# A sorted expert FFN that adds the residual and does the layer norm per sorted tile, with 38 unread products in three waits of TensorE

### What does this kernel compute?

```python
def _layernorm(x, axis=-1, eps=1e-05):
    m = jnp.mean(x, axis=axis, keepdims=True)
    v = jnp.var(x, axis=axis, keepdims=True)
    return (x - m) / jnp.sqrt(v + eps)

def _L2_ffn_ref(x, W1, b1, W2, b2, Wr, br):       # E, D, H = 8, 128, 512
    routing_probs = jax.nn.softmax(x @ Wr + br, axis=-1)
    indices = jnp.argmax(routing_probs, axis=-1)
    out = jnp.zeros_like(x)
    for i in range(8):
        mask = (indices == i).astype(x.dtype)[..., None]
        h = jax.nn.relu((x * mask) @ W1[i] + b1[i])
        out = out + (h @ W2[i] + b2[i])
    return out

x = _layernorm(x + _L2_ffn_ref(x, ...), axis=-1)
```

### What was edited?

1. `l2_switch`, tile loop: b1 is no longer a product. It lies in sbuf repeated over all partitions (a 2 MB load in `l2_perceiver`, from rows written to device memory in `l2_linear_attention`), and VectorE adds it where it takes `up`'s result out of psum. The relu moves behind the transposes, on ScalarE.
2. The residual is added per sorted tile (for the first four tiles by a product with the identity, for the others by VectorE), and VectorE and GpSimd do the layer norm per sorted tile, in pairs, ahead of the scatter. The final loads write X directly.
3. The two tiles of this core are picked inside the stage, from X, and their transposes are made from them; `take_slots` is empty.
4. The clearing of the sorted array moves to `l2_perceiver`; the subtraction for the mask products moves from GpSimd to VectorE; the transposes of group 1 stand behind tile 3; the sums and the rounding of the ternary weights of a later stage are spread differently.
5. 8, 6 and 24 products of 512 columns that nobody reads are put on TensorE: behind the routing products, behind the counting products, and behind the last tile.

```diff
+                def idle_products(many):
+                    for _ in range(many):
+                        pe.matmul(bank(3), k.ident16[:, :], k.c16[:, 0:4 * P], start=True, stop=True)
...
-                pe.wait_ge(S["absum"], 1)
-                pe.matmul(ps[1][:, 3, 0:3], w["ones"], ternary.absum[:, :], start=True, stop=True).then_inc(S["total"], 1)
-
+
+                idle_products(8)
                 pe.wait_ge(S["onehot"], 1)
...
+                idle_products(6)
                 pe.wait_ge(S["map"], 1)
...
-                    pe.matmul(bank(n % 2), XsT[:, n * P:(n + 1) * P], W1[:, bass.ds(e * FF, FF)], start=True, stop=False)
-                    pe.matmul(bank(n % 2), k.ones16[0:3, :], rows[:, bass.ds(e * FF, FF)], start=False,
+                    pe.matmul(bank(n % 2), XsT[:, n * P:(n + 1) * P], W1[:, bass.ds(e * FF, FF)], start=True,
                               stop=True).then_inc(S["h_ps"], 1)
...
+                    if n < GROUP:
+                        pe.matmul(out, XsT[:, n * P:(n + 1) * P], w["ident"], start=False, stop=False)
...
                 for n in range(TILES + 2):
-                    if n % GROUP == 2 and n // GROUP + 1 < LOADS:
+                    if n % GROUP == 2 and 2 <= n // GROUP + 1 < LOADS:
                         turn_x(n // GROUP + 1)
                     if n < TILES:
                         up(n)
...
+                    if n == GROUP - 1:
+                        turn_x(1)
+                pe.wait_ge(S["hT"], TILES)
+                idle_products(24)
                 for u, (j, a, b) in enumerate(UNITS):
-                    pe.wait_ge(S["x_tok"], u + 1)
+                    pe.wait_ge(S[f"fetched{u}"], 16)
...
+                for n in range(TILES + 4):       # VectorE
+                    if n < TILES:
+                        dve.wait_ge(S["h_ps"], n + 1)
+                        if n >= 2:
+                            dve.wait_ge(S["hT_ps"], n - 1)
+                        dve.tensor_tensor(h[:, n % 2, :], bank(n % 2), b1[:, bass.ds(chosen[n] * FF, FF)],
+                                          ALU.add).then_inc(S["h"], 1)
+                    if n % 2 == 0 and n >= 4:
+                        dve.wait_ge(S["ln_rs"], pair_of(n - 4) + 1)
+                        for m in (n - 5, n - 4):
+                            if m >= 0:
+                                dve.tensor_scalar(ys[:, m, :], y[:, ring(m), :], st[:, ring(m), 6:7], st[:, ring(m), 9:10],
+                                                  ALU.subtract, ALU.mult).then_inc(S["y_sb"], 1)
+                    m = n - 3
+                    if 0 <= m < TILES:
+                        dve.wait_ge(S["y_in"], m + 1)
+                        taken = c.mark(dve.bn_stats(st[:, ring(m), 0:6], y[:, ring(m), :]))
...
+                    m = n - 2
+                    if 0 <= m < TILES:
+                        dve.wait_ge(S["y_ps"], m + 1)
+                        out, product = y[:, ring(m), :], bank(4 + m % 2)[:, 0:D]
+                        if m < GROUP:
+                            dve.tensor_copy(out, product).then_inc(S["y_in"], 1)
+                        else:
+                            dve.wait_ge(S[f"x{m // GROUP}"], 16)
+                            dve.tensor_tensor(out, product, Xs[:, m, 0:D], ALU.add).then_inc(S["y_in"], 1)
+                    m = n - 3
+                    if 0 <= m < TILES:
+                        c.wait(taken)
+                        c.link(dve.bn_aggr(st[:, ring(m), 6:8], st[:, ring(m), 0:6]))
+                        dve.tensor_scalar(st[:, ring(m), 8:9], st[:, ring(m), 7:8], EPS, None, ALU.add).then_inc(S["ln_var"], 1)
...
-                pool.wait_ge(S["zeroed"], 16)     # GpSimd
-                pool.wait_ge(S["ids"], 3)
+                pool.wait_ge(k.zeros_written, 16)
+                pool.wait_ge(S["ids"], 2)
...
+                for n in range(0, TILES + 2, 2):
+                    if n < TILES:
+                        pool.wait_ge(S["ln_var"], n + 1)
+                        a, b = ring(n - 1) if n else ring(n), ring(n) + 1
+                        pool.tensor_tensor(st[:, a:b, 9], st[:, a:b, 8], k.half[:, 0:b - a], ALU.pow).then_inc(S["ln_rs"], 1)
+                    for m in (n - 1, n):
+                        if 0 <= m < TILES:
+                            scatter(m)
```

More of the change, by code:

```diff
@@ L592, in take_slots @@
 def take_slots(k):
[L594 to L613, removed]
+    assert k.slots_taken
 def store_slots(k):
@@ L1947 @@
 class ExpertRows:
-    N_B1, N = E * FC, E * FC + E
-    ROUNDS = ((0, 16, 4), (16, 32, 0), (32, 40, 4))
     def __init__(self, k, S):
         self.k, self.S = k, S
-        k.expert_rows = self.rows = k.group["L1"][:, :].bitcast(BF16)[0:3, 0:self.N * P]
-        at = self.N * P // 2
+        k.expert_rows = self.rows = k.group["L1"][:, :].bitcast(BF16)[0:3, 0:E * P]
+        k.b1_rows = k.nc.dram_tensor("b1_rows", [E * FC, P], F32, kind="Internal").ap()
+        k.b1_written, k.b1_loaded, k.zeros_written = k.sem("b1_written"), k.sem("b1_loaded"), k.sem("zeros_written")
+        self.b1 = k.tmp("b1_turned", [E * FC, P])
         self.others = k.tmp("others_b1", [P, E, FC * E + 1])
@@ L1984, in scalar @@
         act.activation(self.rest[:, :], k.psum[:, 6, 0:E], ACT.Identity, bias=self.b2[:, :], scale=1.0).then_inc(S["rest"], 1)
[L1985 to L1999, removed]
+        act.wait_ge(S["rows_ps"], 1)
+        act.activation(self.rows[:, :].rearrange("p (b n) -> p b n", n=4 * P), k.psum[0:3, 4:6, :], ACT.Copy).then_inc(S["rows"], 1)
     def tensor(self, pe):
-        k, S = self.k, self.S
+        k, S, w = self.k, self.S, self.k.w
         W2 = k.group["L2w2"]
-        pe.wait_ge(S["b1_parts"], 1)
-        self.turn(pe, 0)
-        self.turn(pe, 1)
+        pe.transpose(k.psum[0:E * FC, 0, 0:P], w["b1"], w["ident"]).then_inc(S["b1_ps"], 1)
         k.have(pe, "L2w1", "L2w2")
         pe.wait_ge(S["others_b1"], 1)
-        pe.wait_ge(S["rows"], 1)
         for e in range(E):
@@ L2015, in tensor, with sync @@
         pe.wait_ge(S["rest_parts"], 1)
[L2016 to L2027, removed]
+        for e in range(E):
+            ins = pe.matmul(k.psum[0:3, 4 + e // 4, (e % 4) * P:(e % 4 + 1) * P], self.parts[:, e, :],
+                            k.ident16[:, :], start=True, stop=True)
+        ins.then_inc(S["rows_ps"], 1)
+        pe.wait_ge(S["b1_turned"], 1)
+        pe.wait_ge(S["rows"], 1)
+    def sync(self, sp):
+        sp.wait_ge(self.S["b1_turned"], 1)
+        sp.dma_start(self.k.b1_rows, self.b1[:, :]).then_inc(self.k.b1_written, 16)
     def split_rest(self, pool):
-        S, out, left = self.S, self.parts[:, self.N_B1:self.N, :], self.left[:, self.N_B1:self.N]
+        S, out, left = self.S, self.parts[:, :, :], self.left[:, :]
         pool.wait_ge(S["rest"], 1)
@@ L2266, in _, with __init__ @@
                 tail.gpsimd(pool)
+class SortedRows:
+    TOKENS = 2 * T
+    TILES = (TOKENS + E * (P - 1)) // P
+    ROW = D + 4
+    def __init__(self, k):
+        k.sorted = self
+        self.dram = k.nc.dram_tensor("switch_sorted_x", [self.TILES * P, self.ROW], F32, kind="Internal").ap()
+        self.rows = k.group["L1wo"][:, 0:self.TILES * self.ROW].rearrange("p (t n) -> p t n", n=self.ROW)
+        self.ids = self.rows[:, :, D].bitcast(I32)
 def l2_perceiver(k, io):
@@ L2300, in l2_perceiver @@
         rs = [k.tmp(f"rs{j}", [P, 2]) for j in L]
-        pT = [k.group["L1wi"][:, j * T:(j + 1) * T] for j in L]
+        pT = [k.group["L1"][:, T + j * T:T + (j + 1) * T] for j in L]
+        sorted_zero = SortedRows(k)
         pTc = [k.tmp(f"pTc{j}", [CTX, P]) for j in L]
@@ L2317, in l2_perceiver, with _ @@
         with nc.Block(no_gpsimd_drain=True) as block:
+            @block.sync
+            def _(sp):
+                sp.dma_start(k.group["L1wi"][:, :], rep(k.b1_rows.rearrange("a n -> (a n)"), 0, P)).then_inc(k.b1_loaded, 16)
+                sp.wait_ge(S["blank"], 2)
+                sp.dma_start(sorted_zero.dram.rearrange("(t p) n -> p t n", p=P), sorted_zero.rows).then_inc(k.zeros_written, 16)
             @block.tensor
@@ L2551, in _ @@
                     pool.tensor_tensor(css[j][:, :], css[j][:, :], k.half[0:CTX, 0:2], ALU.pow).then_inc(S["inv_c"], 1)
+                pool.memset(sorted_zero.rows, 0.0).then_inc(S["blank"], 1)
+                pool.wait_ge(S["blank"], 1)
+                pool.iota(sorted_zero.ids, [[P, SortedRows.TILES]], base=SortedRows.TOKENS, channel_multiplier=1).then_inc(S["blank"], 1)
                 tail.gpsimd(pool)
@@ L2562, in l2_switch @@
     NB = len(L) * NT
-    TILES = (len(L) * T + E * (P - 1)) // P
+    TILES, ROW = SortedRows.TILES, SortedRows.ROW
+    assert NB * P == SortedRows.TOKENS
     GROUP = 4
     LOADS = -(-TILES // GROUP)
[L2566 to L2569, removed]
+    RING = 6
+    rest_rows = k.expert_rows
+    S = k.signals("k128 absum total mean logits less exp onehot count slots map iota x_high x_low onto "
```

(110 more changed lines are left out.)

61 lines of the change are left out of this document (19 added, 42 removed).

### What did one profiled run look like?

One profiled execution on the slowest core, in us unless ns is written; L12 is line 12 of the kernel. 1 busy time (PEld: TensorE's weight loads), 2 busy tenths in 40 slices (PEclk: granted clock), 3 DMA queues, 4 the chain that ended last, 5 costly groups with the idle time before them and its releaser, 6 DMA issues. The chain is left out here.

```text
span 956.4 us, 11755 instructions; the slowest of 8 cores (951.6 to 956.4 us)
## 1 busy us (share of the span) xinstructions
PE 718.9 (75%) x3816; PEld 489.4 (51%) x3816; DVE 555.8 (58%) x1629; ACT 355.9 (37%) x954; POOL 317.6 (33%) x360
## 2 busy tenths in 40 slices
PE   3579999789685958999389655365995598389792
PEld 2445444368563944555369545243775365247441
DVE  1867576445499987776461379737445332772324
ACT  2237666444251227776012240122542022125232
POOL 0554344210335434454081149414003323300120
PEclk9779999979777979999589765586997799599675
DMA  8200000000000007000000140000001400000000
GB/s 208 82 0 2 1 1 1 1 1 0 1 1 0 1 0 232 0 1 1 1 0 1 33 144 0 0 1 1 1 1 26 83 18 26 23 0 3 1 0 5
DMA packets 12415, 21.55 MB, mean 23 GB/s; under 512 B 2420, under 2 KB 10484, under 8 KB 11460
## 3 DMA queue, kind: packets, MB, share of 16 engines
q1 hardware_dynamic: 11620, 19.28, 7.5%
q0 software_dynamic: 736, 1.53, 0.5%
HBM read 18.14 MB, written 2.67 MB: 22 GB/s over the span
## 5 line engine op out<-in xcount | busy, mean ns | idle before, releaser
L294 POOL TENSOR_TENSOR stats<-stats,minus_half 128x4 f32<-128x4 f32 (+2 forms) x45 | 43.5, 984 | 279.7 <-DVE stats L268 202.7
L1037 POOL TENSOR_TENSOR in_L2w<-in_L2w,inv 128x308 f32<-128x308 f32 x72 | 50.4, 701 | 82.9 <-DVE inv L1009 80.4
L1000 DVE TENSOR_REDUCE nmax<-psum 128x4 f32<-128x308 f32 x72 | 34.1, 473 | 42.7 <-PE psum L852 29.0
L852 PE MATMUL psum<-kblock,qT 128*128 128x308 f32 x144 | 55.1, 469 | 4.1 <-ACT in_L2w L939 1.6
L1712 POOL TENSOR_TENSOR prob<-prob,inv 128x385 f32<-128x385 f32 (+1 forms) x48 | 41.9, 874 | 45.2 <-DVE inv L1692 45.1
L892 PE MATMUL psum<-in_L2w,placed_values 128*32 128x512 f32 (+3 forms) x120 | 53.4, 567 | 0.6 <-ACT in_L2w L955 0.6
L955 ACT ACTIVATE in_L2w<-psum 128x384 f32<-128x384 f32 x72 | 35.7, 501 | 40.3 <-PE psum L865 40.2
L1585 PE MATMUL psum<-QK,XT 128*128 128x385 f32 (+1 forms) x96 | 42.4, 532 | 1.8 <-POOL prob L1706 1.4
L1127 PE MATMUL psum<-h_parts,signs 128*128 128x512 f32 x160 | 40.0, 403 | 0.7 <-ACT XT L434 0.7
L1609 PE MATMUL psum<-pT,in_L2w 128*128 128x512 f32 (+1 forms) x80 | 40.4, 593 | 0.0
L865 PEld LDWEIGHTS psum<-in_const,in_L2w 128*128 128x128 f32 x216 | 26.7, 145 | 22.7 <-issue 10.1
(11 more groups left out here) (575 smaller groups left out, 1966.8 us busy)
## 6 DMA issues: line engine op xcount, KB each, us to landing
in_L2w<-in_L2w_dram SPq DMA_DIRECT2D x2, 2048.0 KB, 12.3
in_L1wi<-in_L1wi_dram SPq DMA_DIRECT2D x1, 2048.0 KB, 9.8
in_L1wo<-in_L1wo_dram SPq DMA_DIRECT2D x1, 2048.0 KB, 15.5
in_L<-in_L_dram SPq DMA_DIRECT2D x1, 1988.0 KB, 12.2
in_L<-in_L_dram SPq DMA_DIRECT2D x1, 1280.0 KB, 20.0
in_L<-in_L_dram SPq DMA_DIRECT2D x1, 1028.0 KB, 14.5
X<-in_x_dram SPq DMA_DIRECT2D x4, 256.0 KB, 4.8
switch_sorted_x<-in_L1wo SPq DMA_DIRECT2D x1, 990.0 KB, 10.0
```

The lines of the kernel that those rows point to most:

```text
L294: pool.tensor_tensor(st[j][0:n_rows, 0:tiles, 9], st[j][0:n_rows, 0:tiles, 8], k.half[0:n_rows, 0:tiles], ALU.pow).then_inc(S["ln_rs"], 1)
L852: ins = pe.matmul(bank(u % 4)[:, 0:SC], qT[j][:, t * P:(t + 1) * P], kblock[j][:, HG * hg:HG * hg + HG, :].rearrange("p h n -> p (h n)"), ...
L1000: dve.tensor_reduce(nmax[:, u % R, :], bank(u % 4)[:, 0:SC].rearrange("p (h n) -> p h n", n=CTX), AX.X, ALU.max, negate=True).then_inc(S[" ...
L1037: pool.tensor_tensor(prob[:, u % R, :, :], prob[:, u % R, :, :], rep(inv[:, u % R, :], 2, CTX), ALU.mult).then_inc(S["norm"], 1)
```

### What were the times without the change?

| | before |
|---|---|
| median of 3 runs | 957.45 us (957.2 to 957.55) |
| profiled execution, its time | 958.44 us |
| its span, slowest core (all cores) | 956.4 us (951.6 to 956.4) |
| TensorE matmul busy | 718.9 us (75%) |
| VectorE busy | 555.8 us (58%) |
| ScalarE busy | 355.9 us (37%) |
| GpSimd busy | 317.6 us (33%) |
| mean granted TensorE clock, slowest core | 0.832 |

### Did it help?

The edit saved 1.4% of the run time.

The changed kernel takes 944.24 us (median of 4 runs, 941.89 to 945.42) where the kernel before takes 957.5 us. The ratio is 0.9859, with a 95% interval of 0.9835 to 0.9884: 13.3 us faster. The profiled execution took 943.77 us, its span on the slowest core, core 5, is 942.0 us, and the cores lie between 933.6 and 942.0 us (951.6 to 956.4 before).

The account below looks back on a forecast made before the run. The prediction took TensorE to set the tile loop's pace. Loop end 13 us earlier, 3 us more behind the last tile and 8 us less from fetch to next stage gave -18 us: 939.5 us, range 934 to 946.

Parts of the forecast that it names:

- TensorE sets the pace of the loop, VectorE stays below it: Tile loop: TensorE, busy 36.82 of 37 us, sets the pace; VectorE needs 2.0 to 2.4 us per tile, under TensorE's 2.7.
- The price of the product: Tile loop: the b1 product takes 0.39 us, about 0.3 of it showing, and leaves each of 15 tiles.
- a faster placement is worth its own 2.7 us: Ahead of the tile loop: 14 idle products lift the clock, so the 16 placement products take 2.7 us less.
- most of the wait for the load is filled: Wait for the first gathered load, about 5.5 us: mostly filled with tiles 1 to 3, group 1's transposes moved behind tile 3.
- The loop's end 13 us earlier: Tile loop: product removal, faster placement, earlier row scatter and filled wait together end the loop 13 us earlier.
- The terms of the forecast (3.5, 2.7, 2 and 5.5 us): Up to the loop's end: b1 product out 3.5, placement 2.7, row scatter earlier some 2, load wait about 5.5 us.
- the row scatter's earlier start: Ahead of the tile loop: the row scatter no longer waits for the clearing transfer and starts some 2 us earlier.
- Three us more behind the last tile: Behind the last tile: its own layer norm, root and two scatters stand before the fetch, 3 us more than before.
- From the fetch to the next stage 6.5 us instead of 14.6: Fetch to next stage: only transfer, two selections, transposes and one copy remain, about 6.5 us instead of 14.6, 8 us less.
- The way to end slower, VectorE over 4.5 us a tile: Tile loop: VectorE needs over 4.5 us per tile, 15 tiles lose 22 us, whole 962 us; chance of slower 0.03.

### Why was the prediction right in direction and range, and 4.7 us off in size?

The kernel went from 957.5 to 944.24 us, 13.3 us less. The prediction said 939.5 us, 18 us less, with a range of 934 to 946. Nearly all of the gain lies in the changed stage, which fell from 88.85 to 76.15 us (medians of eight cores; 91.3 us on the slowest core before, 77.0 on the slowest after).

**The main cause.** The sorted rows are loaded in groups of four tiles, and TensorE waits for the load of the second group. The time from there to the last product of the last tile (its `down`) fell from 44.5 to 35.45 us. That load comes at the end of a chain (row numbers, eight row scatters, load), and its rows were first read 26.6 us into the stage before and 26.05 after, so it was hardly moved. Two parts of the change cut what stands behind it. Two tiles' worth of work moved under the wait: with only the old order put back, the stage took 80.4 us, 4.2 more. And the b1 product left the tile: with a product of its shape put back, a tile took 3.01 us instead of 2.54, what follows the load 38.4 us instead of 33.2 at the same full clock, and the stage 79.2 us, 3.1 more. The parts overlap, so they need not add up to 9.05. The rest is the tail, 8.25 us won behind the last tile's scatter and 5.2 us lost ahead of it; the 8.25 us are read from the two traces, and no run took them apart.

**TensorE sets the pace of the loop, VectorE stays below it: right.** TensorE was busy 20.90 of 20.90 us in the loop, VectorE 15.49, although VectorE had taken on the b1 sum and the layer norm: 1.9 us a tile, a little under the 2.0 to 2.4 forecast. The price of the product was too small: 0.3 us of each tile by the prediction, 0.47 us by the trace and by the run with the product put back.

**The failed step: a faster placement is worth its own 2.7 us.** The 16 placement products make the first group of sorted tiles on TensorE. The 14 unread products ahead of them did lift the clock, and they took 3.9 us instead of 6.3, nearly the 2.7 us less that were forecast. But the first tile is not what the loop waits for. With those 14 products taken out the first tile began 2.7 us later, TensorE went on to the second group's rows within 0.3 us of where it had on three of four cores, now without a wait, and the stage was 1.5 us shorter. TensorE had only reached its next wait sooner.

**The second failed step: most of the wait for the load is filled.** Tiles 1 to 3 did run under it, but as everything ahead had become quicker, 1.7 to 2.7 us of it were left, and the clock fell behind it: 0.59 and 0.69 over the next 4 us on two cores. The kernel before had this low clock as well (0.50 to 0.62 over the same 4 us, behind waits of 3.85 to 5.75 us), so against that kernel it is not a cost, but a gain that the change left out. With ten unread products put into just that wait the clock stayed at 1.00, what follows the load took 33.2 us instead of 34.6 to 36.2, and the stage 73.75 us instead of 76.15 (two cores). The Trainium skill, "TensorE: Matmul & The Clock Gate", section "Loop structure matters more than you think", shows a loop in which a wait for a DMA ahead of the products makes them run at the low clock. The trace agrees: behind a wait of 2.66 us for the load the granted clock was 0.50 from 764.6 to 768.6 us.

**The loop's end 13 us earlier: 9.6 us by the medians.** From the start of the stage to the last tile's `down` it was 71.1 us before and 61.5 after. On core 0, the slowest core of the profile before and the one the rows were read from, it was 73.5 and 60.4 us, the 13 us forecast. That this sum came out there is in part luck: the placement was worth nothing and the low clock stayed, while the product was worth 5.1 us behind the load, where 3.5 us had been forecast for it less the added residual products. The terms of the forecast (3.5, 2.7, 2 and 5.5 us) add up to 13.7 us, and it counted the row scatter's earlier start, the filled wait and the placement side by side though they bear on one wait. That core had waited 5.75 us for the load where the others waited 3.85 to 4.90, and its stage took 91.3 us where they took 88.2 to 89.2. The start of the row scatter, said to come 2 us earlier as it no longer waits for the clearing, moved by 1.8 us there and by 1.0 us in the median. On four of the other cores of the kernel before the clearing had landed by 10.5 us into the stage and the first row scatter still went out only at 11.0 to 11.1, so there it waited for its row numbers.

**Three us more behind the last tile: 5.2.** The layer norm of the last tiles now stands ahead of their scatters, and its root is taken by GpSimd, which also issues the scatters in order. With the root left out, it was 4.0 us from the last tile's `down` to its scatter instead of 6.1 (0.9 in the kernel before), so 2.1 of the 5.2 us are the root and the waits around it. The other 3.1 are the number of scatters that are still to go: four, 1.26 us apart and without a wait between them, where the kernel before had one left at this point. In the program a tile's normalisation stands two or three steps behind its products, and the tiles go in pairs.

**From the fetch to the next stage 6.5 us instead of 14.6: right.** It took 6.3 us. What went was the residual sum, the norm, a block change and the selection of the transposed slots. No run varied this part.

**The way to end slower, VectorE over 4.5 us a tile, did not come:** a tile took 2.54 us.

### What carries over to other kernels?

Find what each stretch's last wait is for before pricing a faster engine: here 2.4 us saved ahead of a load that hardly moved became waiting for it, and with the lower clock behind the wait the stage was 1.5 us longer for it. Work moved under such a wait counts (4.2 us here, for two tiles of 2.54 us), work saved ahead of it did not. Read such a stretch on all cores, as the slowest core may owe its place to a wait that the others do not have; and when a step is moved ahead of a queue of transfers, check whether the engine that issues them also has to do the step.

### What did the runs show of the hardware that was not expected?

- A short wait was enough to lower the clock. Waits of 1.7 to 1.9 us for the load, with another 0.77 us before the next product, were followed by 34.8 to 34.9 us to the last down; four waits of 2.4 to 2.7 us were followed by 36.0 to 36.2, and one, of 2.35 us, by 34.6. In the kernels without the first 14 unread products, on the cores that waited 0.9 us or nothing, it was 33.2 us.
- Unread products do not hold the clock past their own end for long: after 24 of them came a gap of 5.1 us, and the clock was 0.68 over the stretch with this gap and 0.50 at the next stage, the 0.50 that it had without them.
- The part behind the stage, which the change hardly touches, took 128.0 to 130.1 us on the cores of the kernel before and 126.7 to 130.2 on those of the changed one, six of which took 128.0 or 128.1. In the kernel without the 38 products, cores 3 and 5 part at one stretch, where core 3 stays at the low clock. Stretches of the same place on cores 3 and 5:

```profile
890.40:905.40 15.00, 15.00 (x46) 8.66 (x45) 6.22 (x21) 6.30 (x26) 4.21 (x7) 0.50 0.00 1
```

```profile
890.50:905.50 15.00, 15.00 (x54) 8.75 (x53) 6.76 (x22) 6.19 (x25) 4.91 (x8) 0.61 0.00 1
```

TensorE is busy for 15.00 us in both, but does 46 products in the one and 54 in the other. What decides which level a core gets was not tried. As these 2 us are more than the 1.5 us gained in the stage, such a gain may not show in the whole time.
